# Two layers of attention and mixture of experts on one core: attention by chunks of 512 queries, q and k made transposed

## The edit

The attention now goes by chunks of 512 queries: all four groups over the first chunk (4 steps each), then all four over the second (8 steps each). q and k come out of the projection already transposed, one matmul output per half of the rope pair (128 rows are 16 heads by 8 values), 512 tokens wide, with the weights reordered by ScalarE beforehand. Rope, the split into bf16 parts and the rest run on that layout, 1024 columns at a time, and the 96-row stacks are filled by 48 on-chip transfers of 128 KB per layer in place of the turns by TensorE and the copies out of PSUM. The maximum of a head and query tile is taken by one VectorE instruction over up to 1024 keys in two neighbouring banks. The exps are taken one head and up to 512 columns at a time from two single banks. The negated maximum is split into parts by GpSimd before it is turned. The output projection, the second norm and the logits of the first four tiles, and two of the six shared products, are laid between the steps of the second chunk; the last rows of the shared down product and the spill rows are one matmul. The rope table is 1 MB (it was 256 KB). Of the lines taken out the diff below shows only a few; the functions of the kernel before stand above.

```diff
-VW = 32
+VW = HD + 1
+STRIP = 32
 HALF = 512
-NQ = S // HALF
+CH = S // HALF
+CT = NT // CH
...
+NA = CH * NG
+KEY_ORDER = [[0, 1, 2, 3], [0, 4, 5, 6, 7, 1, 2, 3]]
+STEPS = [(a, s) for a in range(NA) for s in range(len(KEY_ORDER[a // NG]))]
 NS = len(STEPS)
+FIRST_STEP = [STEPS.index((a, 0)) for a in range(NA)]
+LAST_STEP = [STEPS.index((a, len(KEY_ORDER[a // NG]) - 1)) for a in range(NA)]
...
+MAX_DONE = [1, 5]
+MAX_TURN = [2, 6]
+UNITS = CT * GH
+LAYER_UNITS = NA * UNITS
+EARLY = UNITS + 12
+EARLIEST = 4
+PV_LAG = 2
...
+def units_until(n):
+    knots = [(0, EARLY)] + [(WORK[STEPS.index((a, MAX_DONE[a // NG]))], (a + 2) * UNITS) for a in range(NA - 1)]
+    keys = np.interp(WORK[n], [k[0] for k in knots], [KEYS[k[1]] for k in knots])
     return int(np.searchsorted(KEYS, keys - 0.5))
...
+        def probs(n, j, heads=1):
+            place = n % 3 * GH + j
+            return probs_b[:, place:place + heads, :]
+        def span(l, w):
+            b = w % 2 if w < LAYER_UNITS // 2 else 5 * (w % 2)
+            return banks[:, b:b + 2, :].rearrange("p b n -> p (b n)")[:, 0:unit_keys(w)]
...
+            def stack(l, p, part, where):
+                c, b = p // 2, 1 - p % 2
+                for f in range(2):
+                    for j in where:
+                        r = j * HD + f * HH
+                        sp.dma_start(qk_st[r:r + HH, :, b, c * HALF:(c + 1) * HALF], parts[:, b, part, f, :]
+                                     ).then_inc(stack_loaded[p], 16)
+            def load_shift(l, a):
+                sp.wait_ge(s2_read, turn_of(l, a) + 1)
+                c, g = divmod(a, NG)
+                sp.dma_start(qk_st[SR:SR + PARTS, g * GH:(g + 1) * GH, 0, c * HALF:(c + 1) * HALF], shift_T[:, :]
+                             ).then_inc(shift_loaded, 16)
...
+                for p in range(PAIRS):
+                    i = l * PAIRS + p
+                    sp.wait_ge(hi_ready, i + 1)
+                    stack(l, p, 0, (0, 2, 4) if p % 2 else (3, 4, 5))
+                    sp.wait_ge(mid_ready, i + 1)
+                    stack(l, p, 1, (1, 3) if p % 2 else (0, 1))
+                    sp.wait_ge(low_ready, i + 1)
+                    stack(l, p, 2, (5,) if p % 2 else (2,))
...
+            def split_max(l, a):
+                pool.wait_ge(s1_read, l * LAYER_UNITS + (a + 1) * UNITS)
+                if l * NA + a:
+                    pool.wait_ge(s2_done, turn_of(*divmod(l * NA + a - 1, NA)) + 1)
+                top = rowmax[:, a % 2]
+                settle(nc.gpsimd.tensor_scalar(shift[:, :, 0, :], top, -1.0, None, ALU.mult))
+                settle(nc.gpsimd.tensor_tensor(maxrest[:, :, :], shift[:, :, 0, :], top, ALU.add))
+                settle(nc.gpsimd.tensor_scalar(shift[:, :, 1, :], maxrest[:, :, :], -1.0, None, ALU.mult))
+                settle(nc.gpsimd.tensor_tensor(maxrest[:, :, :], maxrest[:, :, :], shift[:, :, 1, :], ALU.add))
+                nc.gpsimd.tensor_scalar(shift[:, :, 2, :], maxrest[:, :, :], -1.0, None, ALU.mult).then_inc(shift_ready, 1)
...
+            def high(l, p):
+                i, b = l * PAIRS + p, 1 - p % 2
+                act.wait_ge(rope_sub, i + 1)
+                act.wait_ge(rope_add, i + 1)
+                if p >= 2:
+                    act.wait_ge(stack_loaded[p - 2], 16 * 2 * NB * (l + 1))
+                elif l > 0:
+                    act.wait_ge(shared_added, l * NT)
+                nc.scalar.copy(parts[:, b, 0], work[:, p % 2, 0:2]).then_inc(hi_ready, 1)
+            def middle(l, p):
+                i, b = l * PAIRS + p, 1 - p % 2
+                act.wait_ge(rest_ready, i + 1)
+                nc.scalar.copy(parts[:, b, 1], work[:, p % 2, 0:2]).then_inc(mid_ready, 1)
+            def exps(l, a, s):
+                n = step_number(l, a, s)
+                first, width = columns(a, s)
+                if n >= 3:
+                    act.wait_ge(pv_done, n - 2)
+                for j in range(GH):
+                    u = use_of(l, a, s, j)
+                    act.wait_ge(s2_done, u + 1)
+                    nc.scalar.activation(probs(n, j)[:, 0, 0:width], bank(step_bank(u))[:, 0:width],
+                                         ACT.Exp, scale=HD ** -0.5).then_inc(s2_read, 1)
...
-            def exps(l, g, s):
-                n = (l * NG + g) * NS + s
-                first, width = columns(STEPS[s])
-                if n >= 3:
-                    act.wait_ge(pv_done, n - 2)
-                for pair in range(2):
-                    u = use_of(l, g, s, pair)
-                    act.wait_ge(s2_done, u + 1)
-                    nc.scalar.activation(probs(n, pair)[:, :, 0:width], banks[:, pass2_bank(u):pass2_bank(u) + 2, 0:width],
-                                         ACT.Exp, scale=HD ** -0.5).then_inc(s2_read, 1)
...
+            def rope_products(l, p):
+                c, w = p // 2, work[:, p % 2]
+                table = (rope_sb[:, :, :] if l == 0 else rope_sb[:, ::-1, :])[:, :, c * HALF:(c + 1) * HALF]
+                if l == 0:
+                    dve.wait_ge(rope_loaded[c], 16)
+                for f in range(2):
+                    dve.wait_ge(qk_done, (l * PAIRS + p) * 2 + f + 1)
+                    both = bank(pair_bank(p, f)).rearrange("p (o n) -> p o n", o=1).to_broadcast([P, 2, HALF])
+                    to = w[:, 1:3] if f else w[:, 0:4:3]
+                    nc.vector.tensor_tensor(to, both, table, ALU.mult).then_inc(rope_mul, 1)
+                dve.wait_ge(rope_mul, (l * PAIRS + p) * 2 + 2)
+                nc.vector.tensor_tensor(w[:, 1], w[:, 1], w[:, 3], ALU.add).then_inc(rope_add, 1)
+            def rest(l, p):
+                b, w = 1 - p % 2, work[:, p % 2, 0:2]
+                dve.wait_ge(hi_ready, l * PAIRS + p + 1)
+                nc.vector.tensor_tensor(w, w, parts[:, b, 0], ALU.subtract).then_inc(rest_ready, 1)
+            def low(l, p):
+                i, b = l * PAIRS + p, 1 - p % 2
+                dve.wait_ge(mid_ready, i + 1)
+                nc.vector.tensor_tensor(parts[:, b, 2], work[:, p % 2, 0:2], parts[:, b, 1], ALU.subtract).then_inc(low_ready, 1)
+            def pass1_unit(l, w):
+                n, a = l * LAYER_UNITS + w, w // UNITS
+                if w % UNITS == 0 and a >= 2:
+                    dve.wait_ge(shift_ready, l * NA + a - 1)
+                elif w % UNITS == 0 and l > 0:
+                    dve.wait_ge(shift_ready, l * NA)
                 dve.wait_ge(s1_done, n + 1)
                 if n >= 2:
                     dve.wait_ge(s1_read, n - 1)
+                keys = unit_keys(w)
+                nc.vector.tensor_tensor_reduce(
+                    out=dump[:, n % 2, 0:keys], in0=span(l, w), in1=mask[:, S - keys:S], scale=1.0, scalar=NEG,
+                    op0=ALU.add, op1=ALU.max,
+                    accum_out=rowmax[:, a % 2, unit_tile(w) % CT, w % GH:w % GH + 1]).then_inc(s1_read, 1)
...
+                more_moments(4)
+                more_moments(5)
+                rope_products(l, 0)
+                more_moments(6)
+                more_moments(7)
+                normalize(2 * l, 4)
+                normalize(2 * l, 5)
+                rope_products(l, 1)
+                normalize(2 * l, 6)
+                normalize(2 * l, 7)
+                rest(l, 0)
+                low(l, 0)
+                rest(l, 1)
+                low(l, 1)
+                rope_products(l, 2)
+                rope_products(l, 3)
+                rest(l, 2)
+                low(l, 2)
+                rest(l, 3)
                 if l == 0:
                     dve.wait_ge(mask_ready, 1)
+                for w in range(4):
+                    pass1_unit(l, w)
+                low(l, 3)
+                for w in range(4, EARLY):
+                    pass1_unit(l, w)
+                for a, s in STEPS:
+                    for w in step_units(a, s):
+                        pass1_unit(l, w)
+                    if (a, s) == (NG, 2):
+                        divide(l, 0, 7)
+                    if (a, s) == (NG, 3):
+                        divide(l, 1, 7)
+                    if (a, s) == (NG, 6):
+                        attention_add(l, 0, 7)
+                    if (a, s) == (NG, 7):
+                        attention_add(l, 1, 7)
+                        normalize(2 * l + 1, 0)
+                    if (a, s) == (NG + 1, 0):
...
+            def product_qk(l, p):
+                c = p // 2
+                pe.wait_ge(wqk_ready, 4 * (l + 1))
+                pe.wait_ge(side_copied, l * SIDES + SIDE_XT[4 * c + 3] + 1)
+                for f in range(2):
+                    if p >= 2:
+                        pe.wait_ge(rope_mul, (l * PAIRS + p - 2) * 2 + f + 1)
+                    elif l > 0:
+                        pe.wait_ge(shared_added, (l - 1) * NT + (8 if p else 4))
+                    for k in range(KT):
+                        last = nc.tensor.matmul(bank(pair_bank(p, f)), wqk_sb[:, k, 2 * (p % 2) + f, :],
```

(129 more changed lines are left out.)

1070 lines of the change are left out of this document (512 added, 558 removed).

## The program it belongs to

```python
# H = 256, 16 heads, hd = 16, S = 1024
Q, K, V = proj(Wq), proj(Wk), proj(Wv)          # from _layernorm(x)
Q, K = rope(Q), rope(K)                          # layer b: c = sin, s = cos
scores = einsum('bhqd,bhkd->bhqk', Q, K) * hd ** -0.5
scores = where(mask, scores, -inf)               # causal
attn = softmax(scores, axis=-1)
out = einsum('bhqk,bhkd->bhqd', attn, V)
out = out.transpose(0, 2, 1, 3).reshape(B, S, H) @ Wo.T
...
x = x + _L0_attn_a_ref(_layernorm(x), ...)
x = x + _L0_ffn_ref(_layernorm(x), ...)
x = x + _L0_attn_b_ref(_layernorm(x), ...)
x = x + _L0_ffn_ref(_layernorm(x), ...)
```

## The kernel as it stood

| | |
|---|---|
| median of 3 runs | 591.72 us (591.02 to 593.63) |
| the profiled execution | 593.11 us, its span 591.4 us |
| TensorE busy | 532.3 us (90%), 3249 instructions; weight loads 282.4 us |
| VectorE busy | 355.4 us (60%) |
| ScalarE busy | 306.3 us (52%) |
| GpSimd busy | 210.9 us (36%) |
| mean granted clock of TensorE | 0.95 of full speed |
| last product with v, first layer | ends at 193.9 us |
| first matmul of the experts, first layer | 237.7 us |
| last matmul of the feed-forward, first layer | 291.9 us |
| last product with v that the chain shows, second layer | ends at 486.5 us |
| first matmul of the experts, second layer | 530.3 us |

### Profiler output for the unedited kernel

One profiled execution on the slowest core, in us unless ns is written; L12 is line 12 of the kernel. 1 busy time (PEld: TensorE's weight loads), 2 busy tenths in 40 slices (PEclk: granted clock), 3 DMA queues, 4 the chain that ended last, 5 costly groups with the idle time before them and its releaser, 6 DMA issues.

```text
span 591.4 us, 10195 instructions
## 1 busy us (share of the span) xinstructions
PE 532.3 (90%) x3249; PEld 282.4 (48%) x3249; DVE 355.4 (60%) x1068; ACT 306.3 (52%) x514; POOL 210.9 (36%) x372
## 2 busy tenths in 40 slices
PE   7688899999998999999878877999999899989995
PEld 5465433333322863777646553333332228547774
DVE  3788798888800765222567879878886018732217
ACT  2788426666688322332046793466667863223320
POOL 5643113131322217574144441232223214275630
PEclk9999659999999999999987998599999999999998
DMA  8700000030322841231500000001212419022326
GB/s 300 242 3 2 0 3 2 2 111 3 112 66 84 216 130 41 68 103 67 153 0 1 2 1 1 3 2 43 71 40 74 127 28 269 19 63 71 97 67 197
DMA packets 37139, 42.59 MB, mean 72 GB/s; under 512 B 6709, under 2 KB 34197, under 8 KB 37088
## 3 DMA queue, kind: packets, MB, share of 16 engines
q1 hardware_dynamic: 33744, 33.26, 18.8%
q0 software_dynamic: 3072, 8.16, 4.3%
q10 hardware_dynamic: 272, 0.52, 0.2%
HBM read 30.20 MB, written 11.53 MB: 71 GB/s over the span
## 4 chain that ended last, share of the span: by engine, by line
PE 64%; DVE 12%; issue 11%; ACT 7%; POOL 6%; POOLq 0%; ACTq 0%; DVEq 0%
PE banks L989 11%; PE banks L1029 11%; PE banks L1013 9%; PE banks L1262 7%; PE banks L1280 5%; ACT probs L608 4%; PE banks L1295 4%; PE banks L1040 3%; PE banks L1110 3%; PE banks L1207 2%; POOL at_rank L565 2%; DVE dump L759 2%; PE banks L1050 2%; PE banks L1078 1%; DVE stage L899 1%
## 5 line engine op out<-in xcount | busy, mean ns | idle before, releaser
L759 DVE CUSTOM_DVE_ANT_0 dump<-banks,mask 128x128 bf16<-128x128 f32 (+3 forms) x256 | 118.3, 485 | 22.3 <-PE banks L989 21.5
L989 PE MATMUL banks<-arena 96*128 96x512 bf16 (+3 forms) x384 | 116.0, 356 | 15.7 <-DVE rowmax_a L763 7.9
L608 ACT ACTIVATE probs<-banks 128x1024 f32<-128x1024 f32 (+3 forms) x128 | 100.7, 841 | 44.7 <-PE banks L1013 43.9
L1013 PE MATMUL banks<-arena 99*128 99x512 bf16 (+3 forms) x384 | 95.4, 339 | 5.3 <-ACT probs L608 4.2
L763 DVE TENSOR_REDUCE rowmax_a<-banks 128x1 f32<-128x512 f32 x128 | 88.0, 688 | 18.4 <-PE banks L989 18.0
L989 PEld LDWEIGHTS banks<-arena 96*128 96x128 bf16 x384 | 37.4, 100 | 73.5 <-issue 50.3
L505 POOL TENSOR_SCALAR_AFFINE_SELECT probs<-probs 128x256 f32<-128x256 f32 x80 | 32.3, 409 | 99.1 <-ACT probs L608 98.5
L1013 PEld LDWEIGHTS banks<-arena 99*128 99x128 bf16 x384 | 28.4, 100 | 76.2 <-ACT probs L608 47.2
L1029 PE MATMUL banks<-probs,arena 128*32 128x512 f32 (+3 forms) x512 | 56.2, 511 | 0.3 <-ACT norms L614 0.3
L608 ACT ACTIVATE stage<-banks 128x1024 f32<-128x1024 f32 (+2 forms) x64 | 45.3, 762 | 15.6 <-PE banks L1013 15.4
L1040 PE MATMUL banks<-ident_b,parts_all 128*96 128x128 bf16 x512 | 38.3, 230 | 12.0 <-DVE arena L775 10.1
(11 more groups left out here) (134 smaller groups left out, 809.1 us busy)
## 6 DMA issues: line engine op xcount, KB each, us to landing
arena<-wgu_dram SPq DMA_DIRECT2D x32, 352.0 KB
arena<-wdown_dram SPq DMA_DIRECT2D x32, 176.0 KB
y_dram<-o_tok SPq DMA_DIRECT2D x16, 256.0 KB, 5.4
probs<-y_dram SPq DMA_DIRECT2D x16, 256.0 KB, 5.0
xn_dram<-norms SPq DMA_DIRECT2D x16, 128.0 KB, 4.6
x_sb<-x_dram SPq DMA_DIRECT2D x8, 128.0 KB, 4.0
out_dram<-x_sb SPq DMA_DIRECT2D x8, 128.0 KB, 2.1
wsgu_sb<-wsgu_dram SPq DMA_DIRECT2D x1, 704.0 KB, 6.1
```

Of the source, the lines that this page charges most:

```text
L608: nc.scalar.activation(probs(n, pair)[:, :, 0:width], banks[:, pass2_bank(u):pass2_bank(u) + 2, 0:width], ACT.Exp, scale=HD ** -0.5).then_ ...
L759: nc.vector.tensor_tensor_reduce(out=dump[:, n % 2, 0:width], in0=scores, in1=mask[:, HALF - width:HALF], scale=1.0, scalar=NEG, op0=ALU.a ...
L989: nc.tensor.matmul(bank(b)[:, 0:width], heads(0, g * GH + j)[0:SR, t * P:(t + 1) * P], heads(1, g * GH + j)[0:SR, first:first + width], st ...
L1013: last = nc.tensor.matmul(bank(pass2_bank(u) + j)[:, 0:width], heads(1, h)[0:SA, kt * P:(kt + 1) * P], heads(0, h)[0:SA, q0:q0 + width], s ...
```

## On the chip

Run time went up by 36.1%.

The changed kernel takes 805.52 us (801.13 to 809.93), the kernel before in the same runs 591.39 us: a ratio of 1.361, 95% interval 1.3526 to 1.3694. The profiled execution spans 799.1 us against 591.4.

| stage | before | after |
|---|---|---|
| layer's start to the first score matmul of the second pass | 82.2, 82.6 | 138.6, 120.6 |
| from there to the last product with v | 111.1, 111.7 | 175.5, 176.5 |
| from there to the first expert matmul | 44.4, 44.5 | 38.9, 38.9 |
| from there to the end of the down product | 53.8, 53.8 | 49.8, 49.7 |

A forecast was written before the change was run, and what follows sets the result against it. The prediction took VectorE to set the attention's new pace. It summed 18 us won up to the attention's end and 24 us behind it to 42 us, giving 550 us, range 525 to 582.

The forecast's parts named there:

- the sum: Whole kernel: 18 us together up to the attention's end plus 24 us behind it, 42 us, giving 550 us.
- what the transfers replace: Projections: copies and turns fall away, 21.4 us of ScalarE and 19.0 us of TensorE per layer.
- VectorE sets the new pace: Attention: VectorE, with 107 us of maxima a layer, becomes the engine that sets the pace.
- The price: VectorE's maxima in the attention: 1.22 us for 1024 keys against 0.685 + 0.687 before; 64 units save 10 us.
- TensorE's own work: Attention: score and value products keep their columns, so TensorE, busy 28.36 of 30 us before, gains nothing there.
- The rival named in the prediction: Second pass: TensorE waits on VectorE and ScalarE's banks, 0.2 us per score matmul, 38 us a layer, about 625 us; slower 0.08.
- The exps' price: ScalarE in the attention: 1.023 us for two heads becomes 2 x 0.594; 96 pairs add about 15 us.
- the first maxima: Ahead of the attention: first maximum near 42 us in the first layer, 46 us after the second layer's start.
- The two layers' gains of 12 and 7 us: Attention ends near 182 us instead of 194, in the second layer some 7 us earlier: 18 us together.
- The tail: Behind the attention: fewer output projection and norm tiles, moved shared products, fewer down-product matmuls save about 12 us a layer, 24 us.
- 140 us from the first maximum: Attention: 107 us of maxima, 8 us of first-chunk work, 20 us of exps, 5 us of waits, 140 us in all.

## Review

### Why the prediction was wrong

**The outcome and its causes.** 550 us were forecast, 805.5 measured. The main cause is the rows that the stack transfers write: with their destination rows spread over the partitions, and nothing else changed, the kernel took 685.0 us, 120 us less. On top of that, two score banks instead of four cost 47 us: with the clearing of the scratch rows moved ahead of the transfers the kernel took 684.4 us, and with four score banks besides, 637.5 us. (With the four banks the second shared product also went behind the attention, where the stages grew by 11 us over both layers; the attention itself fell by 58 us. VectorE still read as many columns for each maximum.) Cutting VectorE's maxima to 128 keys gave another 24 us with four banks (637.5 to 613.1) and 12 us with two (684.4 to 672.7, a single time).

**What remains.** Some 22 us over the kernel before remain even then, and the attention is about 26 us a layer longer than before. No run takes this apart, but the traces say where TensorE's time went. The first layer's attention in the kernel before, and in the one with spread rows, four banks and short maxima (the stretch and its length, then busy us and instructions of TensorE, its weight loads, VectorE, ScalarE and GpSimd, then granted clock, DMA share, GB/s):

```profile
82.20:193.30 111.10, 104.39 (x714) 34.01 (x713) 67.02 (x217) 76.70 (x109) 29.11 (x73) 0.97 0.17 51
```

```profile
66.90:204.20 137.30, 128.19 (x840) 48.96 (x840) 37.69 (x226) 89.17 (x214) 37.37 (x107) 0.91 0.15 45
```

TensorE is busy for 24 us more, in a stage that is 26 us longer. By groups of matmuls (their times overlap, so they add up to more) the work moved in, which is projections, turns, logits and one shared product, makes up 15 us; the first-pass scores grow by 11 us, as 164 of them fall into this stage where it was 127; the second-pass scores take 6 us more. The stage ahead of the attention is some 15 us a layer shorter in return.

**The transfers had no price in the sum.** This is the step of the prediction that failed most. It counted what the transfers replace (21.4 us of ScalarE and 19.0 us of TensorE a layer) and let the transfers themselves run free beside the rest. Each moves 128 KB in 1 KB pieces into eight neighbouring partitions. They took a median of 1.989 us each on the one queue, 90.7 us for the 48 of the first layer. What a reader should see in the profile is this: bandwidth and DMA share disagree (the last two columns). First the changed kernel from 60 to 80 us, then the kernel before while it loads into 128 partitions, then the kernel with spread rows while it fills its stacks:

```profile
60.00:80.00 20.00, 0.37 (x2) 0.14 (x2) 0.07 (x1) 1.04 (x1) 0.00 (x0) 0.50 0.57 56
```

```profile
0.00:20.00 20.00, 14.46 (x77) 9.88 (x77) 7.86 (x20) 7.38 (x13) 11.66 (x38) 1.00 0.94 322
```

```profile
50.00:57.00 7.00, 4.28 (x12) 1.96 (x11) 3.11 (x10) 1.69 (x3) 0.00 (x0) 0.50 0.54 185
```

The DMA share is 0.57 at 56 GB/s, while the loads reached 322 GB/s at 0.94. Written 12 partitions apart, the same transfers moved 185 GB/s at a share of 0.54, and each took 0.613 us on the queue. That is close to the shortest that any of them took in the changed kernel, 0.602 us: there the first twelve took 0.60 to 0.73 us, and from 31 us on each took 1.45 to 3.07 us. So 0.613 us looks like the time to issue a transfer, and the rest of the 1.989 us like a wait for those ahead of it.

The Trainium skill, page "SBUF — State Buffer", section "Door 1: The DMA port swizzle", says that DMA bandwidth depends on how many of 16 ports the partitions reach, that four neighbouring partitions share one, and that a port gives about 27 GB/s. By that rule eight aligned neighbours reach two ports, an estimate of 54 GB/s, and eight rows that lie 12 apart reach eight, an estimate of 218 GB/s. The traces agree with the first, 56 GB/s, and stay 15% under the second, 185 GB/s, in a kernel that also has to issue each transfer.

The page "DMA: Bandwidth & Descriptors" of the Trainium skill, section "Why a DMA increments its semaphore by 16 and not by 1", says that a transfer is split over as many engines, at most 16, as divide the outermost dimension of both sides. Eight rows give eight engines. The shares of 0.57 and 0.54, about half, fit this, but it can't explain the rate, since the spread rows also number eight.

**What stood behind the transfers.** In the same queue came the clearing of the scratch rows (21.5 us) and then the 12 KB that hold the first maxima. These were ready at 99 us, were issued at 133.6 us, and the first score matmul of the second pass started at 138.6 us. In the second layer, which has no clearing, the first maxima were ready at 497.7 us, were issued behind the last stack transfer at 507.5 us, and the score matmul started at 523.4 us. With spread rows the first maxima of the first layer waited for the queue for 4 us instead of 34, without any change of order; with the clearing ahead of the stacks as well the time stayed (685.0 and 684.4 us).

**"VectorE sets the new pace" failed.** The second step that failed is that VectorE would set the pace of the attention. The price was right (1.22 us forecast for 1024 keys, 1.223 us measured), but taking 55 us a layer from VectorE's 92 us of maxima gave only 12 us of 684. What held the attention back was the exchange between TensorE and ScalarE over two banks. One step of the changed kernel, the lines of TensorE's matmuls and of ScalarE from the timeline (start, us):

```profile
230.53 0.60 PE L1166 MATMUL banks<-arena 99*128 99x512 bf16 x2
230.97 0.54 PE L1144 MATMUL banks<-arena 96*128 96x512 bf16 x2
231.01 2.17 ACT L663 ACTIVATE probs<-banks 128x512 f32<-128x512 f32 x4 [2.47 <-PE banks L1166]
231.66 0.88 PE L1166 MATMUL banks<-arena 99*128 99x512 bf16 x2 [0.15 <-ACT probs L663]
232.38 0.54 PE L1144 MATMUL banks<-arena 96*128 96x512 bf16 x2
232.85 1.05 PE L1179 MATMUL banks<-probs,arena 128*17 128x512 f32 x8
233.84 0.66 PE L1186 MATMUL banks<-ident,o_all 128*128 128x128 f32 x4
234.33 0.38 PE L1166 MATMUL banks<-arena 99*128 99x512 bf16 x1
```

TensorE fills two banks, does a unit of the first pass (the scores of one head and query tile for the maxima, here two matmuls), and waits for ScalarE to empty a bank before the third score matmul at 231.66 us. It then does a unit, the value product and a piece of moved work. ScalarE has long finished its four exps, at 231.01 + 2.17 = 233.18 us, and has nothing to read until the next scores, whose matmul starts at 234.33 us. Neither is busy all the time, and the step takes 234.33 - 230.53 = 3.8 us. The same step with four banks and full maxima (TensorE's matmuls):

```profile
151.60 0.60 PE L1168 MATMUL banks<-arena 99*128 99x512 bf16 x2
152.04 0.54 PE L1146 MATMUL banks<-arena 96*128 96x512 bf16 x2
152.42 0.60 PE L1168 MATMUL banks<-arena 99*128 99x512 bf16 x2
152.85 0.54 PE L1146 MATMUL banks<-arena 96*128 96x512 bf16 x2
153.32 1.05 PE L1181 MATMUL banks<-probs,arena 128*17 128x512 f32 x8
154.31 0.66 PE L1188 MATMUL banks<-ident,o_all 128*128 128x128 f32 x4
154.80 0.60 PE L1168 MATMUL banks<-arena 99*128 99x512 bf16 x2
```

The third score matmul starts 0.82 us after the first and not 1.13 us, the fourth follows without a gap, and the step takes 154.80 - 151.60 = 3.2 us. The kernel before kept four banks for scores, three for the maxima and one for the products with v. The changed one has two for scores, four for the maxima, since a wide one needs two neighbouring banks, one for the products with v and one for the work moved into the attention.

**TensorE's own work was not in the sum.** This is the third step that failed. The prediction had TensorE gain nothing in the attention and then left it out, though it was busy for 28.36 of 30 us there before. Even with four banks and short maxima, which leave VectorE 38 us of work in the stage, the first layer's attention lasted 204.2 - 47.3 = 157 us from the first maximum, where 140 were forecast, and TensorE was busy for 128 of the last 137 us.

**The rival named in the prediction was real, but under-rated.** It said that TensorE might stand by turns at VectorE's wait and at ScalarE's two single banks, for 625 us in all. Its 38 us a layer compare with (684.4 - 613.1) / 2 = 36 us a layer for banks and maxima together, and all that could make the kernel slower had been given a chance of 0.08. In part this nearness is luck: the trace shows 14.3 us of idle time ahead of the 192 score matmuls of a layer, 0.07 us each and not 0.2; the rest of the gain lies in shorter matmuls and shorter maxima. The rival left the transfers out, and so did the upper end of the range.

**The exps' price held and didn't matter.** Single-head exps cost ScalarE more, as forecast (0.595 us for 512 columns), but with four banks and short maxima, pairs and single heads gave 610.9 and 613.1 us.

**What held.** With the rows spread, the matmuls for the first maxima began at 42.7 us and 43.6 us after the second layer's start, forecast 42 and 46; in the changed kernel they began at 78.9 us and 74.4 us after it. The two layers' gains of 12 and 7 us ahead of the attention's end add up to 19 us, where the sum had 18, which changes nothing. The tail was forecast 24 us shorter over both layers; the stages behind the attention are (44.4 + 53.8 + 44.5 + 53.8) - (38.9 + 49.8 + 38.9 + 49.7) = 19 us shorter. The attention was forecast to last 140 us from the first maximum; with spread rows and two banks it lasted 246.9 - 42.7 = 204 us, with four banks and full maxima 215.2 - 46.8 = 168 us.

**The clock that was given back bought nothing.** From the mean granted clock of each span, whose levels are 0.5 and 1, TensorE stood at 0.5 for (1 - 0.818) x 2 x 799.1 = 291 us in the changed kernel and for 59 us before, most of it while it waited ahead of the attention. Small matmuls ahead of and between the early score matmuls of the kernel with spread rows and early clearing cut that time from 162 to 121 us and left the kernel at 681.9 us after 684.4, with overlapping intervals. So 41 us of low clock ahead of the first exps were no cause; for the low clock inside the attention (some 35 us a layer) this is not shown.

### What to carry to other kernels

Before copies through PSUM are traded for on-chip transfers, multiply the transfers' number by a measured time each, and look at which partitions they write: when a stretch shows a DMA share of half or more at few GB/s, change the destination rows before anything else, since the order of rows in a contraction is free. When PSUM banks are moved from one use to another, draw one step of the in-order matmul queue and see how many banks of work each consumer has ahead of it; sums of busy time by engine don't show the waits that fall between them.

### What the hardware showed unexpectedly

Eight neighbouring destination partitions held a 128 KB transfer at 1.989 us and the rate at 56 GB/s; with eight partitions 12 apart it took 0.613 us on the queue and the rate was 185 GB/s, with pieces, bytes and queue the same. And raising TensorE's granted clock from a mean of 0.881 to 0.911, ahead of the first exps, bought nothing measurable while its queue was waiting for other engines.
